# Loading the first stacks of a decoder segment in two halves of eight heads

### What does this kernel compute?

```python
x = _layernorm(x + _L0_attn_ref(x, ...))      # causal attention
x = _layernorm(x + _L0_xattn_ref(x, ctx, ...)) # masked attention, cross attention, feed-forward
x = _layernorm(x + _L0_ffn_ref(x, ...))       # 32 experts, 4 chosen for each token
x = _layernorm(x + _L1_attn_ref(x, ...))      # causal attention in a window of 128
x = _layernorm(x + _L1_xattn_ref(x, ctx, ...)) # cross attention
x = _layernorm(x + _L1_ffn_ref(x, ...))       # 8 experts, 256 tokens each

# each attention, for each batch and head:
scores = q @ k.T / sqrt(8)                    # 256 x 256, masked
out = softmax(scores) @ v
```

### What was edited?

In the first step of each segment (steps 0 and 12) the stack is loaded in two sets of transfers, heads 0 to 7 and then heads 8 to 15. The first set and the mask row count on a semaphore of their own, on which chunk 0 of the scores waits; chunk 8 waits for the second set. Other steps load as before.

```diff
@@ -295,6 +295,7 @@
         squared, k_masked = map(s_, ("squared", "k_masked"))
         base_ready, stats_ready, moments_ready, normed = map(s_, ("base_ready", "stats_ready", "moments_ready", "normed"))
         out_stored = s_("out_stored")
+        first_half = s_("first_half")
 
         f_xT, f_turned, f_up, f_h, f_down, f_read, ff_loaded = map(s_, (
             "f_xT", "f_turned", "f_up", "f_h", "f_down", "f_read", "ff_loaded"))
@@ -397,7 +398,15 @@
 
         def loads_until(n):
 
-            return sum(NPART + 1 + sends_mask(j) for j in range(n % 3, n + 1, 3))
+            return sum(NPART + 1 + (sends_mask(j) and not in_halves(j)) for j in range(n % 3, n + 1, 3))
+
+        def in_halves(n):
+
+            return n in (SEGMENTS[0][0], SEGMENTS[1][0])
+
+        def first_half_until(n):
+
+            return (NPART + 2) * (1 if n == SEGMENTS[0][0] else 2)
 
         block = ctx.enter_context(nc.Block())
 
@@ -522,16 +531,25 @@
                         sp.wait_ge(keys_stored, 16)
                     sp.dma_start(stackK[MASK_ROW:MASK_ROW + 1, buf, :, :],
                                  key_mask_dram[r:r + 1, :].rearrange("a (o t) -> a o t", o=1).broadcast_to([1, NH, S]))\
-                        .then_inc(stack_loaded[buf], 16)
+                        .then_inc(first_half if in_halves(n) else stack_loaded[buf], 16)
                 sp.wait_ge(q_stored, 16 * NPART * (n + 1))
-                rows = NPART * DH
+                if in_halves(n):
+                    load_stacks(n, slice(0, HH), first_half)
+                    load_stacks(n, slice(HH, NH), stack_loaded[buf])
+                else:
+                    load_stacks(n, slice(0, NH), stack_loaded[buf])
+
+            def load_stacks(n, heads, loaded):
+
+                buf, par, rows = n % 3, n % 2, NPART * DH
+                cols = slice(heads.start * S, heads.stop * S)
                 for o in range(NPART):
-                    sp.dma_start(stackQ[o * rows:(o + 1) * rows, buf, :, :],
-                                 q_parts_dram[par].rearrange("d s n -> (d s) n")).then_inc(stack_loaded[buf], 16)
+                    sp.dma_start(stackQ[o * rows:(o + 1) * rows, buf, heads, :],
+                                 q_parts_dram[par, :, :, cols].rearrange("d s n -> (d s) n")).then_inc(loaded, 16)
                 sp.wait_ge(k_stored, 16 * (n + 1))
-                sp.dma_start(stackK[0:NPART * rows, buf, :, :],
+                sp.dma_start(stackK[0:NPART * rows, buf, heads, :],
                              k_parts_dram[par].rearrange("b p t -> (b p t)").rearrange("(r o n) -> r o n", r=rows, o=1)
-                             .broadcast_to([rows, NPART, NH * S])).then_inc(stack_loaded[buf], 16)
+                             [:, :, cols].broadcast_to([rows, NPART, cols.stop - cols.start])).then_inc(loaded, 16)
 
             def send_max(n, half):
 
@@ -655,7 +673,9 @@
                 qb, h0 = score_of(c)
                 layer, buf, kw = n // B, n % 3, klen(n // B, qb)
                 at = m_at["s", n, c]
-                if c == 0:
+                if c == 0 and in_halves(n):
+                    pe.wait_ge(first_half, 16 * first_half_until(n))
+                if c == (HH if in_halves(n) else 0):
                     pe.wait_ge(stack_loaded[buf], 16 * loads_until(n))
                 if at >= 3:
                     pe.wait_ge(m_used, at - 2)
```

### What did one profiled run look like?

One profiled execution on the slowest core, in us unless ns is written; L12 is line 12 of the kernel. 1 busy time (PEld: TensorE's weight loads), 2 busy tenths in 40 slices (PEclk: granted clock), 3 DMA queues, 4 the chain that ended last, 5 costly groups with the idle time before them and its releaser, 6 DMA issues.

```text
span 761.2 us, 16260 instructions
## 1 busy us (share of the span) xinstructions
PE 606.3 (80%) x5967; PEld 453.5 (60%) x5968; DVE 499.0 (66%) x1742; ACT 329.2 (43%) x698; POOL 202.9 (27%) x249
## 2 busy tenths in 40 slices
PE   3789999999999976669986035989999995257992
PEld 1667766666656554559986024767766653236992
DVE  3656899998998558764411237667999943666544
ACT  2145656666776632214433012546666661003430
POOL 5111110122221233076631755021111010035411
PEclk9998999999999977769999557989999996557996
DMA  4444554423331400018883144323333120001310
GB/s 115 112 112 101 150 117 110 104 58 84 95 94 35 127 2 28 1 38 226 251 197 113 45 118 108 90 62 90 94 84 75 27 86 28 0 12 49 106 33 28
DMA packets 66609, 64.76 MB, mean 85 GB/s; under 512 B 7977, under 2 KB 60898, under 8 KB 63650
## 3 DMA queue, kind: packets, MB, share of 16 engines
q1 hardware_dynamic: 63602, 57.68, 28.8%
q0 software_dynamic: 2928, 6.04, 3.9%
HBM read 51.14 MB, written 12.06 MB: 83 GB/s over the span
## 4 chain that ended last, share of the span: by engine, by line
PE 46%; DVE 22%; issue 11%; DMA 9%; POOL 5%; ACT 3%; SPq 2%; POOLq 0%; DVEq 0%; ACTq 0%
PE ps L688 6%; PE ps L709 5%; PE ps L666 5%; PE ps L899 4%; DVE ps L1351 4%; DMA stackK<-k_parts_dram 3%; PE ps L913 3%; PE ps L1011 2%; PE ps L691 2%; PE ps L721 2%; PE ps L985 2%; DMA wd_b<-in_L_ffn_wd 2%; PE ps L670 2%; DVE mx L1355 2%; POOL rstd L1974 2%
## 5 line engine op out<-in xcount | busy, mean ns | idle before, releaser
L1123 ACT ACTIVATE arena<-ps 128x512 f32<-128x512 f32 (+1 forms) x320 | 173.2, 554 | 85.1 <-PE ps L691 29.9
L688 PE MATMUL ps<-stackQ,stackK 76*128 76x256 bf16 (+1 forms) x640 | 143.9, 270 | 11.1 <-DMA stackQ<-mT 11.1
L666 PE MATMUL ps<-stackK,stackQ 73*128 73x256 bf16 (+1 forms) x640 | 129.7, 275 | 15.8 <-DMA stackK<-k_parts_dram 14.3
L1355 DVE TENSOR_REDUCE mx<-ps 128x2 f32<-128x256 f32 (+1 forms) x192 | 110.5, 596 | 43.2 <-PE ps L670 24.1
L1351 DVE CUSTOM_DVE_ANT_0 ps<-ps,given 128x256 f32<-128x256 f32 x256 | 100.9, 451 | 3.8 <-PE ps L666 3.6
L688 PEld LDWEIGHTS ps<-stackQ,stackK 76*128 76x128 bf16 x640 | 60.5, 99 | 64.9 <-issue 28.3
L709 PE MATMUL ps<-arena,v_aug 128*32 128x256 f32 (+1 forms) x1280 | 95.8, 373 | 1.9 <-ACT arena L1123 1.1
L1974 POOL TENSOR_TENSOR rstd<-var_eps,neg_half 128x2 f32<-128x2 f32 x36 | 25.4, 707 | 211.6 <-DVE var_eps L1412 211.5
L666 PEld LDWEIGHTS ps<-stackK,stackQ 73*128 73x128 bf16 x640 | 64.4, 103 | 24.9 <-DMA stackK<-k_parts_dram 15.1
L691 PE MATMUL ps<-givenT,ident_b 128*128 128x256 bf16 x256 | 63.3, 273 | 0.0
L1985 POOL DMA_INDIRECT slot_rows<-x_dram,tok x40 | 44.2, 1106 | 44.2 <-DVE tok L1623 34.1
(11 more groups left out here) (291 smaller groups left out, 1194.9 us busy)
## 6 DMA issues: line engine op xcount, KB each, us to landing
stackQ<-q_parts_dram SPq DMA_DIRECT2D x60, 192.0 KB
stackK<-k_parts_dram SPq DMA_DIRECT2D x20, 576.0 KB
wg_b<-in_L_ffn_wg SPq DMA_DIRECT2D x16, 256.0 KB, 3.7
wu_b<-in_L_ffn_wu SPq DMA_DIRECT2D x16, 256.0 KB, 4.1
wd_b<-in_L_ffn_wd SPq DMA_DIRECT2D x16, 256.0 KB, 4.6
q_parts_dram<-q_parts SPq DMA_DIRECT2D x60, 64.0 KB
k_parts_dram<-k_parts SPq DMA_DIRECT2D x20, 192.0 KB
slot_y_dram<-y_rows SPq DMA_DIRECT2D x32, 80.0 KB, 2.6
```

Of the source, the lines that this page charges most:

```text
L666: mm = pe.matmul(dst, stackQ[0:KEY_ROWS, buf, h, qb * P:(qb + 1) * P], stackK[0:KEY_ROWS, buf, h, 0:kw], start=True, stop=kind in (KEYS, G ...
L688: mm = pe.matmul(dst, stackK[:, buf, h, kb * P:(kb + 1) * P], stackQ[:, buf, h, q0:S], start=True, stop=kind == KEYS)
L1123: act.activation(probsT[:, unit % 3, i:i + 2, q0:S], psE[:, at % 3, :].rearrange("p (h q) -> p h q", h=2)[:, :, q0:S], ACT.Exp, scale=SCAL ...
L1355: mm = dve.tensor_reduce(mx[:, qb, h:h + 2], psM[:, at % 3, :].rearrange("p (h k) -> p h k", h=2)[:, :, 0:kw], AX, ALU.max, negate=True)
```

### How fast was the old version?

| | |
|---|---|
| median of 3 runs | 760.17 us (758.02 to 760.89) |
| profiled execution | 762.94 us, span 761.2 us |
| mean granted TensorE clock | 0.878 |
| busy: PE / PEld / DVE / ACT / POOL | 606.3 / 453.5 / 499.0 / 329.2 / 202.9 us |
| chain that ended last | PE 46%, DVE 22%, issue 11%, DMA 9%, POOL 5% |
| of it, DMA stackK<-k_parts_dram | 3% |
| 3 waits of PE L666 for DMA stackK<-k_parts_dram | 14.3 us |

### Faster or slower?

Faster: a run takes 0.61% less time than it did.

The kernel takes 756.75 us (median of 12 runs) against 760.47 us before (12 runs beside them): ratio 0.9939, interval 0.9914 to 0.9963, a gain of 4.6 us with 2.8 to 6.5 as its bounds. The profiled execution took 754.21 us with a span of 752.5 us, 8.7 us shorter than the one before, which is more than the timing gives. Of these 8.7 us, 1.8 lie between the store of the keys of step 11 and that of step 12 (217.85 us before, 216.03 after), where nothing was changed.

A forecast was written before the change was run, and what follows sets the result against it. Bound taken: one chain storing query and key parts to memory, loading them back as a stack, then starting the scores. Gains of 4 us (second segment) and 1.2 (first) sum to 5.2: 760.2 - 5.2 = 755.0 us, range 751.8 to 759.2.

The forecast's parts named there:

- Second segment, forecast 4 us: Start of the second segment: with half the stack awaited, first chunks begin near 448 instead of 452.05; gain about 4 us.
- First segment, forecast 1 to 1.5 us: Start of the first segment: maxima land near 31.5 instead of about 32.6, VectorE free earlier; gain 1 to 1.5 us.
- The bound given by the projection ahead of the scores: First segment: TensorE's projection ends at 20.35, so scores that started at 23.13 can begin at most 2.8 us earlier.
- The steps between only shift: Steps between the segment starts, and the mixtures: a chain that only shifts, adding nothing to the 5.2 us.
- The way to the other side: Half-length rows spread less well over 16 engines, added issues delay first-segment stores; segment starts lose 1.5 us together, 761.7 us.

### Why was the prediction right?

**Main cause.** TensorE used to wait for the whole stack at the head of the second segment. With half of it, its scores start 7.8 us after the first transfer is issued instead of 9.85 us, and the projections of the next step, the next stack's load and the transfer of the maxima all follow at their old lengths. With only that step in halves the kernel ran at 0.9942 of the time before (interval 0.9910 to 0.9973), 4.4 us faster, nearly all of the 0.9939 of the full change. With both steps loaded in halves but the scores waiting for both, it ran at 1.0025: the earlier start is the cause, not the smaller transfers.

**The total.** Forecast: 5.2 us gained, 755.0 us, likely faster by over 0.5%. Measured: 4.6 us (2.8 to 6.5), a ratio of 0.9939, and 756.75 us. The path was right, the waits for the stack at the head of both segments; but in both segments the forecast size was reached by another sum than mine, and that is in part luck.

**Second segment, forecast 4 us: the size held, the step that led to it was mis-sized.** I said that the first chunks would begin near 448 us, about 5.8 us after the first transfer's issue, by counting half the bytes at the rate of the whole load. They began after 7.8 us: a head start of 2.05 us and not 4. Held back until the first half had landed, the second half left the first at 6.28 us; issued right behind it, it costs the first 1.3 to 1.5 us, and I had left that out. With the whole stack loaded in halves and the scores waiting for both, they started after 10.27 us instead of 9.85; four more issues and rows of half the length come together there, and which of them costs the 0.4 us stays open. The gain came near 4 us all the same, since the head start grew on its way: in the traces it was 1.5 us at the store of step 13's keys, 2.3 at step 14 and 2.6 at step 15 (2.1, 3.3 and 4.1 with step 12 alone in halves). That growth came with TensorE's clock, which falls to the lower level while the engine waits for the maxima of step 12. It stayed there for 6.8 us in these two kernels and for 10.2 us in the kernel before; over the stretch from the first transfer's issue to the store of step 15's keys it was low for 28.1 and 23.4 us instead of 31.0. With the second half held back the fall lasted 10.2 us again, though the clock was low for only 27.4 us in all, as it had risen sooner; there the lead, 3.6 us at the first score, was 3.4 at step 15 and did not grow. So the head start goes through about one for one. What the clock adds, up to some 2 us in one execution, came with the earlier start but was not separated from it.

**First segment, forecast 1 to 1.5 us: the figure fits, the way to it failed.** The bound given by the projection ahead of the scores was not reached: the scores start at 21.13 instead of 23.13 us, and TensorE still waited 0.72 us for the load. I then had the maxima land 1 us earlier, near 31.5 instead of about 32.6. They landed 0.8 us later (33.1 instead of 32.3 us), behind the load of step 1, which the four added issues had pushed back from 24.01 to 24.87 us. Before, TensorE was busy until 32.69 us and had no wait for them; now it waited 2.28 us and went on at 33.17. VectorE, which I had counted on as free earlier, did begin its next memset and mask 2.0 us earlier (32.94 instead of 34.94 us), but of that only 0.33 us was left when TensorE took up the projections of step 2. The 1.15 us at the store of step 2's keys came with the clock, which rose to its upper level at 41.1 instead of 43.2 us. That it rose sooner in all three kernels that start step 0 on its first half (41.1 us in the change, 39.4 with step 0 alone in halves, 37.0 with step 12's second half held back, against 43.2, 44.3 and 42.4 in the three that do not) suggests that the earlier work brings it on; no run separates the two. With step 0 alone in halves the kernel ran at 0.9988 (0.9959 to 1.0017), a gain of 0.9 us in the timing; the traces of those three kernels are 2.8 us shorter over this segment than the other three, in the mean. 1.2 us fits both, and zero is not excluded.

**The steps between only shift: not quite.** Between 56 and 64 us the mean granted clock was 0.57 before and 1.00 after, and the store of step 3's keys was 4.0 us ahead where that of step 2's had been 1.15. It is not the change's doing in a way one can count on. The kernel with halves and no early start also kept 1.00 there. The one with step 12 alone in halves, the same as the kernel before up to that point, had 0.79, and the one with the second half held back in step 12, the same as the change up to that point, had 0.70.

**The way to the other side.** I had feared that transfers of half the row length spread worse and that the added issues delay the later stores, 1.5 us lost together. What did show was 0.4 to 0.7 us more for the whole stack and 0.86 us more until the next load is issued, both smaller than the head starts of about 2 us.

### What carries over to other kernels?

Where an engine waits for one large load and can use its first part alone, waiting for the part is worth the part's head start, provided that what follows has no other gate: here a head start of 2 us at the opening of the second segment went through, where the next transfers hung on TensorE's work, and one of 2 us in the first segment shrank to 0.3, where the maxima stood behind another load in the queue. Size the first part by its issues and its bytes, and count that the second part, issued right behind it, delays it (1.3 to 1.5 us for equal halves here). To judge such a split, undo the early wait alone: that tells the price of the split, smaller transfers and more issues together, from the worth of the start.

### What did the runs show of the hardware?

Transfers issued later on the same queue slowed earlier ones: 288 KB of keys and 3 x 96 KB of queries were there for TensorE 7.5 to 7.8 us after the first issue with as much again behind them, and after 6.28 us without, one execution each. The Trainium skill, DMA: Bandwidth & Descriptors, "Two DMAs through the same engine are not ordered", says that within one queue of one engine descriptors start in order but are pipelined. The 1.3 to 1.5 us that the later transfers cost the earlier ones are in line with that, though no run here shows single engines.

A small transfer behind a large one on the same queue waited for it: the maxima (12 KB), issued at 28.01 instead of 30.02 us, landed at 33.1 instead of 32.3 us, each time at the end of the load of 1152 KB ahead of them.

While the stacks load, the queues move 176 to 195 GB/s at a DMA share of 0.77 to 0.86, gathers and stores included. The same page of the Trainium skill, "Why a DMA increments its semaphore by 16 and not by 1", has a transfer run on the largest number of engines up to 16 that divides the slowest dimension of both sides; for the 24 and 72 rows here that is 12, an estimate of three quarters of the engines. The share of 0.77 that the trace before shows between 18 and 20 us agrees with it, though it does not show the engines one by one.

The granted clock between 56 and 64 us came out as 0.57 in one kernel and 0.79 in another that is the same up to there, and as 1.00 and 0.70 in a second such pair. From the store of step 2's keys to that of step 3's it took 22.5 and 21.0 us in the first pair, and 19.6 and 22.7 us in the second. A single profiled pair with an 8.7 us difference of spans therefore said little about a change worth 4.6 us.
